# Expert outputs to two lanes and one sum at the end, and four experts' weights behind the first row loads

### Which function is being tuned?

```
x = x + attn(layernorm(x))                  # 32 heads of 128, decayed linear attention, RMS norm, gate, out_w
h = layernorm(x)
logits = h @ W_gate + b_gate                # 1024 x 8
top_idx = top_k(logits, 2)
y_all = relu(einsum("bsd,edh->bseh", h, W_e) + b_e)
x = x + mean(take_along_axis(y_all, top_idx), axis=2)
```

### Which lines change?

`out` is no longer filled with the residual ahead of the experts. Each row carries, beside its token number, the larger of its two slots; VectorE compares it with the end of the tile's expert's area, so that a row of the token's first expert goes to one half of a DRAM tensor `lanes` and that of its second to the other half (empty rows go to a spare part). GpSimd stores each tile there with a plain indirect scatter, three in flight, without the waits between experts. A row buffer is reloaded once its tile is transposed and its place taken. One lane is loaded into SBUF (`given[0]`) when the tiles of experts 0 to 6 have landed, and added to `xs`; the other (`given[1]`) is loaded tile by tile after the last scatter, added, and each sum is stored. The weights of experts 4 to 7 are loaded after the first seven row loads, and the later row loads come behind them on the same queue. Two warming matmuls are left out, and the preparation of blank rows is shorter. The diff, cut to its core:

```diff
-        LATE = 6
+        LATE = 4
...
-            def store(t):
-                sp.wait_ge(x2_ready, t + 1)
-                sp.dma_start(out[t * P:(t + 1) * P, :], xs[:, t, :]).then_inc(out_sent, 16)
...
             for e in range(LATE, EXPERTS):
                 expert(e)
-            for e in range(LATE, EXPERTS):
-                sp.wait_ge(we_in[e], 32)
-                sp.sem_inc(at_hand, 1)
             for n in range(AHEAD, SLOT_TILES):
+                if n == AHEAD + 5:
+                    for e in range(LATE, EXPERTS):
+                        sp.wait_ge(we_in[e], 32)
+                        sp.sem_inc(at_hand, 1)
                 at = nc.sync.value_load(slot_tile[0:1, n:n + 1], min_val=0, max_val=DUMMY + DUMMIES - 1)
-                sp.wait_ge(f_added[(n - AHEAD) % 3], 16 * landed(n - AHEAD))
+                sp.wait_ge(gt_turned, n - AHEAD + 1)
+                sp.wait_ge(goes_ready, n - AHEAD + 1)
                 sp.dma_start(rows[n % AHEAD][:, :], slots_at[at]).then_inc(rows_in[n % AHEAD], 16)
+
+            sp.wait_ge(order_ready, 2)
+            firsts = [nc.sync.value_load(first_lane[0:1, j:j + 1], min_val=16 * 2, max_val=16 * landed(SLOT_TILES - 1))
+                      for j in range(TURNS)]
+            for j in range(TURNS):
+                sp.wait_ge(f_added[j], firsts[j])
+            for k in range(2):
+                sp.dma_start(given[0][:, k * G1:(k + 1) * G1, :],
+                             lanes[LANE + TOKENS + k * HALF:LANE + TOKENS + (k + 1) * HALF, :].rearrange(
+                                 "(t p) h -> p t h", p=P)).then_inc(first_in, 16)
+            for n in range(SLOT_TILES - TURNS, SLOT_TILES):
+                sp.wait_ge(f_added[n % TURNS], 16 * landed(n))
+            for t in range(TILES):
+                sp.dma_start(given[1][:, t, :], lanes[LANE + t * P:LANE + (t + 1) * P, :]).then_inc(second_in[t], 16)
+            for t in range(TILES):
+                sp.wait_ge(sum_ready, t + 1)
+                sp.dma_start(out[t * P:(t + 1) * P, :], xs[:, t, :]).then_inc(out_sent, 16)
             sp.wait_ge(out_sent, 16 * TILES)
...
-            def add_rows(n):
-
-                counts = [nc.gpsimd.value_load(after[j][0:1, n:n + 1], min_val=16, max_val=16 * landed(n - j - 1))
-                          for j in range(min(n, 2))]
-                for j, count in enumerate(counts):
-                    pool.wait_ge(f_added[(n - j - 1) % 3], count)
-                if counts:
-                    pool.sem_inc(apart, 1)
-                if n >= 3:
-                    pool.wait_ge(f_added[n % 3], 16 * landed(n - 3))
-                pool.wait_ge(rows_in[n % AHEAD], 16 * (n // AHEAD + 1))
+            def give_rows(n):
+
+                if n >= TURNS:
+                    pool.wait_ge(f_added[n % TURNS], 16 * landed(n - TURNS))
+                pool.wait_ge(goes_ready, n + 1)
                 pool.wait_ge(relu_ready, n + 1)
                 nc.gpsimd.indirect_dma_start(
-                    out, bass.IndirectOffsetOnAxis(ap=rows[n % AHEAD][:, IDC:IDC + 1].bitcast(I32), axis=0),
-                    relu[n % 4][:, :], None, compute_op=ALU.add).then_inc(f_added[n % 3], 16)
-
-            pool.wait_ge(plan_ready, 2)
-            pool.wait_ge(order_ready, 2)
-            pool.wait_ge(out_sent, 16 * TILES)
+                    lanes, bass.IndirectOffsetOnAxis(ap=goes_to[:, n:n + 1], axis=0),
+                    relu[n % 4][:, :], None).then_inc(f_added[n % TURNS], 16)
+
             for n in range(SLOT_TILES):
-                add_rows(n)
-            for n in range(SLOT_TILES - 3, SLOT_TILES):
-                pool.wait_ge(f_added[n % 3], 16 * landed(n))
...
-                elif n == 0:
-                    act.wait_ge(out_sent, 16 * TILES)
...
+                dve.wait_ge(slot_ready, 2 * m + 1)
+                dve.wait_ge(ids_made, 1)
+                nc.vector.tensor_tensor(yacc[:, m * G2:(m + 1) * G2, IDC + 1], slots[:, m * G2:(m + 1) * G2, 0],
+                                        slots[:, m * G2:(m + 1) * G2, 1], ALU.max).then_inc(slot_ready, 1)
...
-                link(nc.vector.tensor_scalar(spare[:, :], which[:, :], EXPERTS - 0.5, None, ALU.is_gt))
-                for j in range(2):
-                    link(nc.vector.tensor_tensor(alike[j][:, j + 1:], which[:, j + 1:], which[:, 0:SLOT_TILES - j - 1],
-                                                 ALU.is_equal))
...
+                nc.vector.tensor_scalar(edge[:, :], slot_expert[:, :], float(AREA), float(AREA),
+                                        ALU.mult, ALU.add).then_inc(order_ready, 1)
+                link(nc.vector.tensor_tensor(leads[:, :], rc[:, LEAD:LEAD + LEADS],
+                                             ends[:, EXPERTS - 2:EXPERTS - 1].broadcast_to([P, LEADS]), ALU.is_lt))
+                link(nc.vector.tensor_scalar(leads[:, :], leads[:, :], 16.0, None, ALU.mult))
+                with nc.allow_low_precision(reason="sums of whole numbers below 2 ** 8"):
+                    nc.vector.tensor_reduce(first_lane[:, :], leads[:, :].rearrange("p (a j) -> p j a", j=TURNS), AX_X,
+                                            ALU.add).then_inc(order_ready, 1)
...
+                if n == 0:
+                    dve.wait_ge(order_ready, 2)
+                link(nc.vector.tensor_scalar(lower[:, n:n + 1], rows[n % AHEAD][:, IDC + 1:IDC + 2], edge[:, n:n + 1],
+                                             float(TOKENS), ALU.is_ge, ALU.mult))
+                nc.vector.scalar_tensor_tensor(goes_to[:, n:n + 1], rows[n % AHEAD][:, IDC:IDC + 1],
+                                               rc[:, SPARE + n % TURNS:SPARE + n % TURNS + 1],
+                                               lower[:, n:n + 1], ALU.max, ALU.add).then_inc(goes_ready, 1)
...
+            dve.wait_ge(first_in, 2 * 16)
+            for t in range(TILES):
+                nc.vector.tensor_tensor(xs[:, t, :], xs[:, t, :], given[0][:, t, :], ALU.add).then_inc(first_added, 1)
+            for t in range(TILES):
+                dve.wait_ge(first_added, t + 1)
+                dve.wait_ge(second_in[t], 16)
+                nc.vector.tensor_tensor(xs[:, t, :], xs[:, t, :], given[1][:, t, :], ALU.add).then_inc(sum_ready, 1)
...
-            keep_warm(11)
+            keep_warm(9)
```

More of the change, by code:

```diff
@@ L34 @@
 KVN = TILES - 1
+G2 = 2
 LAST = HEADS + 1
@@ L49 @@
 BASE = ENDS + EXPERTS * EXPERTS
-AFTER = BASE + EXPERTS
-UPPER = AFTER + 2 * SLOT_TILES
+IDS = BASE + EXPERTS
+SPARE = IDS + TILES
+TURNS = 3
+LEAD = SPARE + TURNS
+LEADS = (SLOT_TILES + TURNS - 1) // TURNS * TURNS
+UPPER = LEAD + LEADS
 RCOLS = UPPER + P
+LANE = TURNS * P
 class Phase:
@@ L115, in layer @@
         gh = [sb(f"gh{j}", [P, TOKENS], F32R) for j in range(2)]
-        gl = [sb(f"gl{j}", [P, TOKENS], F32R) for j in range(2)]
+        gl0 = sb("gl0", [P, TOKENS], F32R)
+        at_gl = here()
+        gl1 = sb("gl1", [P, TOKENS], F32R)
+        gl = [gl0, gl1]
         raw, wh, wl = [raw0, raw1], [wh0, wh1], [wl0, wl1]
         qT, kT, gT, qdT = [qT0, qT1], [kT0, kT1], [gT0, gT1], [qdT0, qdT1]
-        at_x = here()
         xs = sb("xs", [P, TILES, HID])
@@ L144, in layer @@
         blank = sb("blank", [P, ROW])
-        spare_ids = sb("spare_ids", [P, DUMMIES, ROW - IDC], I32)
         at_piece = here()
         piece = sb("piece", [P, HID])
+        at_piece_hi = here()
         piece_hi = sb("piece_hi", [P, HID], F32R)
@@ L169, in layer @@
         slot_tile = sb("slot_tile", [P, SLOT_TILES], I32)
-        spare = sb("spare", [P, SLOT_TILES])
-        alike = [sb(f"alike{j}", [P, SLOT_TILES]) for j in range(2)]
-        after = [sb(f"after{j}", [P, SLOT_TILES], I32) for j in range(2)]
+        leads = sb("leads", [P, LEADS])
+        first_lane = sb("first_lane", [P, TURNS], I32)
+        edge = sb("edge", [P, SLOT_TILES])
+        lower = sb("lower", [P, SLOT_TILES])
+        goes_to = sb("goes_to", [P, SLOT_TILES], I32)
         be = over("be", [P, EXPERTS, HID], early)
@@ L177, in layer @@
         xT = [over("xT0", [P, HC, P], at_sq), over("xT1", [P, HC, P], at_gt)]
-        gxh, gxl = ([over(f"{n}{j}", [P, HC, P], at_x + (2 * j + k) * 4 * HC * P, F32R) for j in range(2)]
-                    for k, n in enumerate(("gxh", "gxl")))
+        gxh = [over("gxh0", [P, HC, P], at_gl, F32R), over("gxh1", [P, HC, P], at_piece_hi, F32R)]
+        gxl = [over("gxl0", [P, HC, P], at_gl + 4 * HC * P, F32R), over("gxl1", [P, HC, P], at_piece, F32R)]
+        given = [over(f"given{k}", [P, TILES, HID], early + 4 * EXPERTS * HID + 4 * k * TILES * HID) for k in range(TOP_K)]
         rows = [over(f"rows{j}", [P, ROW], at_rows + 4 * (HID + 8) * j) for j in range(AHEAD)]
@@ L195, in layer @@
         slot_rows = slots_at.rearrange("n p c -> (n p) c")
+        lanes = nc.dram_tensor("lanes", (LANE + TOP_K * TOKENS, HID), F32).ap()
         x_in = [sem(f"x_in{t}") for t in range(TILES)]
@@ L266, in layer @@
         order_ready = sem("order_ready")
-        apart = sem("apart")
```

(65 more changed lines are left out.)

### What did one profiled run look like?

How to read it: one execution, slowest core, us unless ns; L and a number is a source line. 1 busy time by engine, 2 the same in 40 slices (tenths; PEclk the granted TensorE clock), 3 DMA queues, 4 the chain that set the end, 5 groups by cost and what they waited for, 6 DMA issues and landing times.

```text
span 1296.8 us, 21845 instructions
## 1 busy us (share of the span) xinstructions
PE 1256.8 (97%) x7352; PEld 1088.4 (84%) x7352; DVE 501.8 (39%) x1053; ACT 445.3 (34%) x914; POOL 287.5 (22%) x222
## 2 busy tenths in 40 slices
PE   5999999999999999999999999999999999998985
PEld 4898888989898888888898989888888989874764
DVE  6233334343434333343424343333334343483332
ACT  4333333333333333333333333333333333332222
POOL 3221122121222121122121122111122121213243
PEclk9999999999999999999999999999999999997988
DMA  8222221122222222221122222222221122299886
GB/s 286 86 86 86 86 67 56 65 85 85 85 85 85 69 85 85 85 66 61 59 85 85 85 85 85 69 85 85 85 69 57 61 85 86 70 349 323 219 147 95
DMA packets 53795, 131.75 MB, mean 102 GB/s; under 512 B 6592, under 2 KB 10816, under 8 KB 49408
## 3 DMA queue, kind: packets, MB, share of 16 engines
q1 hardware_dynamic: 49056, 120.78, 28.6%
q0 software_dynamic: 4704, 10.52, 4.5%
HBM read 83.13 MB, written 48.15 MB: 101 GB/s over the span
## 4 chain that ended last, share of the span: by engine, by line
PE 90%; DMA 4%; DVE 2%; issue 1%; POOLq 1%; ACT 0%; POOL 0%; SPq 0%; DVEq 0%
PE ps_proj L1166 14%; PE ps_proj L1168 14%; PE ps_proj L1167 14%; PE ps_vo L1166 9%; PE ps_vo L1168 9%; PE ps_vo L1167 9%; PE ps_o L1233 4%; PE ps_s L1192 4%; PE ps_o L1238 4%; PE ps_kv L1228 4%; PE ps_t L1190 2%; DMA out<-sq,rows 2%; DMA out<-relu,rows 1%; PE ps_t L1450 1%; DMA xs<-x 1%
## 5 line engine op out<-in xcount | busy, mean ns | idle before, releaser
L1166 PE MATMUL ps_proj<-xl,wh 128*128 128x512 f32 x768 | 324.3, 422 | 1.9 <-DVE xl L818 1.9
L1168 PE MATMUL ps_proj<-xh,wl 128*128 128x512 f32 x768 | 302.7, 394 | 0.0
L1167 PE MATMUL ps_proj<-xh,wh 128*128 128x512 f32 x768 | 300.4, 391 | 0.0
L581 ACT ACTIVATE kn<-ps_t,cst 128x128 f32<-128x128 f32 x210 | 77.3, 368 | 431.1 <-PE ps_t L1190 431.1
L859 DVE TENSOR_TENSOR pm<-ps_s,cst 128x128 f32<-128x128 f32 x240 | 70.0, 292 | 338.2 <-PE ps_s L1192 338.2
L456 POOL TENSOR_TENSOR qdT<-qT,cst 128x512 f32<-128x512 f32 x62 | 94.6, 1525 | 383.8 <-ACT qT L613 202.9
L1168 PEld LDWEIGHTS ps_proj<-xh,wl 128*128 128x128 f32 x768 | 144.5, 188 | 33.9
L1166 PEld LDWEIGHTS ps_proj<-xl,wh 128*128 128x128 f32 x768 | 145.6, 190 | 24.0 <-DVE xl L818 2.8
L1167 PEld LDWEIGHTS ps_proj<-xh,wh 128*128 128x128 f32 x768 | 145.8, 190 | 22.7
L1166 PE MATMUL ps_vo<-wl,xh 128*128 128x256 f32 x512 | 154.5, 302 | 0.0
L444 POOL TENSOR_TENSOR sqacc<-sqacc,sq 128x512 f32<-128x512 f32 x59 | 76.3, 1293 | 329.3 <-ACT sq L566 329.3
(11 more groups left out here) (200 smaller groups left out, 1926.2 us busy)
## 6 DMA issues: line engine op xcount, KB each, us to landing
raw<-weights SPq DMA_DIRECT2D x33, 1280.0 KB, 6.9
slots_at<-blank SPq DMA_DIRECT2D x64, 258.0 KB, 7.4
piece<-experts SPq DMA_DIRECT2D x32, 256.0 KB, 2.9
pieces_hi<-piece_hi SPq DMA_DIRECT2D x32, 256.0 KB, 2.0
pieces_lo<-piece_lo SPq DMA_DIRECT2D x32, 256.0 KB, 2.0
we<-pieces_hi SPq DMA_DIRECT2D x8, 1024.0 KB, 11.6
we<-pieces_lo SPq DMA_DIRECT2D x8, 1024.0 KB, 13.8
rows<-slots_at SPq DMA_DIRECT2D x23, 258.0 KB, 3.5
```

Of the source, the lines that this page charges most:

```text
L581: nc.scalar.activation(kn_sb[:, :], ps_t[:, 0:HD], ACT.Copy, scale=cst[prev][:, KD:KD + 1]).then_inc(kn_ready, 1)
L1166: nc.tensor.matmul(ps, stat[0], mov[1], start=first, stop=False)
L1167: nc.tensor.matmul(ps, stat[0], mov[0], start=False, stop=False)
L1168: return nc.tensor.matmul(ps, stat[1], mov[0], start=False, stop=last)
```

### How fast was the old version?

| what | value |
|---|---|
| median of 3 runs | 1298.03 us (1297.2 to 1298.73) |
| profiled execution, its span | 1298.58 us, 1296.8 us |
| TensorE matmul busy | 1256.8 us (97%) |
| VectorE, ScalarE, GpSimd busy | 39%, 34%, 22% |
| expert weights, 1024 KB loads, issue to landing | 11.6 and 13.8 us |
| rows<-slots_at, 258 KB, issue to landing | 3.5 us |
| a 256 KB store of a piece during the heads | 2.0 us |
| adding store of a tile, issue to landing (min, median, max) | 4.8, 5.3, 7.6 us |
| scatter of rows to the slots (min, median, max) | 6.5, 7.0, 9.7 us |
| stores of xs to out, 256 KB (min, median, max) | 8.3, 12.5, 19.3 us |

### What was expected?

The expert stage was taken as bound by TensorE as long as its rows are there. The terms -2.5 - 9.6 + 4.5 + 9.8 gave about +2 us, trimmed to +1: 1299 us, range 1292.5 to 1304.5.

### Faster or slower?

About level: a run takes 0.37% more time than it did.

The changed kernel takes 1304.24 us (median of 6 runs, 1302.8 to 1304.89) where the kernel before took 1298.99 us in the same rounds: a ratio of 1.0037, 95% interval [1.0026, 1.0049]. It is slower by 0.37%. The profiled span is 1302.7 us, 5.9 us longer than before.

The account below looks back on a forecast made before the run.

Parts of the forecast that it names:

- The rows come 2.5 us sooner: Start of the expert stage: first row load, freed of the stores and weights, 2.5 us sooner, transposes at about 1193.4.
- Lanes without order give back 9.6 us of TensorE's time: Expert stage, 23 tiles: without ordered adding stores holding back row buffers, 78 us instead of 87.6.
- The eighth row tile stalls TensorE by 3 to 4 us: Row tile 7, behind 8.4 MB of weights, lands at 1220.7 but is wanted at 1217: 3 to 4 us stall.
- The clock: TensorE after the stall for row tile 7: may run at a lower clock; stall term entered as +4.5 us.
- The end grows by 9.8 us: After TensorE's end: scatter 7.5 us, loads, sums and stores 11.5, exit about 4; 23 us instead of 13.2.
- The strongest way to the other side: Expert stage and end: row tile 7 in time, no stall, end's loads and stores overlap well: 1293.5 us.

### Why was the prediction right?

The main cause of the slower time is that the 8.4 MB of weights of experts 4 to 7 stand ahead of the row tiles from the eighth on in one queue. TensorE waited 11.2 us for the eighth row tile (of 128 rows) and ran the tile after it 2.5 us slower, 13.7 us in all. With only two experts behind the row loads the same kernel took 1292.75 us, and with all four but the next row loads put between them 1293.17 us, against 1304.24 us for the change; both are 0.36% and 0.35% faster than the kernel before, where the change is 0.37% slower. So the rest of the change (two lanes, row buffers released earlier, no stores of the residual ahead) is worth about 5 us, and the place of the weights costs about twice that in it. In the kernel before, the same move of the weights alone cost 0.38%. The cause is order in the queue, not a lack of bandwidth: from 1202 to 1222 the DMA engines moved 392 to 401 GB/s in the change and 394 to 400 GB/s with the row loads put between the weights.

The prediction was 1299 us, between 1292.5 and 1304.5; the measured 1304.24 lies just inside, on the side that was held the likeliest by a little (slower, 0.36). The mechanisms were all there, but the sizes of the terms were off and partly made up for each other. That the time lies inside the range is luck: with the stall at its measured size and the other terms as forecast, the sum would have been +11.4 instead of +2.2, some 1309 us and outside it.

- *The rows come 2.5 us sooner, because stores and two experts' weights no longer stand beside the scatters.* Right: 2.9 us. The DMA engines moved 204 GB/s instead of 401 in the 10 us before, and a scatter landed in 3.1 us (median) instead of 7.0. Either half is enough: with only the weights moved and the stores kept a scatter landed in 3.4 us and the transposes began at 1193.0, and with the stores gone but the weights of experts 4 and 5 loaded ahead as before they began at 1192.2.
- *Lanes without order give back 9.6 us of TensorE's time.* Right: 9.7 us. After the slow tile 16 tiles ran at 3.2 us without a stop. Another 2.3 us, which I had not counted, come from the first tile: it took 5.2 us instead of 7.5, at a granted clock of 1.00 where the kernel before had 0.76 and then 0.50. TensorE had stood for 1.47 us before it instead of 3.29. That is not the lanes' doing: with the row loads put between the weights TensorE stood for 2.56 us and the first tile took 7.6 us again, at 0.58.
- *The eighth row tile stalls TensorE by 3 to 4 us, 4.5 with the clock.* This is the term that was mis-sized: 13.7 us, a wait of 11.2 and 2.5 for the clock. I had the tile land at 1220.7 and wanted at 1217; it landed at 1225.7 and was wanted at 1214.5. The first error came from taking 400 GB/s from the first load on: from 1190.2 to 1225.7 the engines moved 12.5 MB at 351 GB/s in the mean (175 and 294 GB/s from 1190 to 1198), 4.3 us longer than at 400. The kernel before already showed such a start, with 262 and 293 GB/s from 1194 to 1202. The five scatters beside the loads, 1.3 MB, were within what I had allowed. The second error came from the faster first tile. A difference between two nearly equal times takes up all errors of both.
- *The clock.* While TensorE stood idle the granted clock fell to 0.50, its 1.2 GHz level, and was still there from 1226 to 1230, after the rows had come; from 1230 to 1234 it was 0.89, and the second tile after the wait took 3.2 us again. That cost 2.5 us, where I had counted about 1.
- *The end grows by 9.8 us.* Too large: 7.1. The plain scatter of the last tile landed in 2.94 us after it was issued, where the adding store had taken 4.8 to 7.6, so that 5.3 us passed from the last matmul to the last landing where I had counted 7.5; and from the last scatter's landing to the end of the span, loads, sums, stores and exit took 14.8 us (1287.9 to 1302.7) instead of 15.5.
- *The strongest way to the other side: the eighth tile in time, 1293.5 us.* This is what the two variants show, at 1292.75 and 1293.17 us, though the change as it was made did not come there.

The Trainium skill, on the page "DMA: Bandwidth & Descriptors" (section "Queues, rings and completion order"), says that on each DMA engine the descriptors of one queue are consumed in ring order. This case is in line with it: issued at 1211.96 behind the weights, the eighth row tile took 13.7 us to land, where the 16 row loads from it on took 3.0 us in the median; issued behind a quarter of the weights, it took 9.3 us and came 20 us sooner.

SyncE could not issue that load before 1211.96, 16 us after its buffer was free, because the weight loads ahead of it took up to 5.9 us each to be issued. That is the same full queue and hardly a second cause: from 1190.2 to 1225.7 the queue of SyncE's loads moved 11.1 MB, and seven row loads, eight weight loads and this one are 10.5 MB. Behind the same weights an earlier issue could have saved under 2 us (an estimate: 0.6 MB at 351 GB/s).

What stays open: by their ratios the two variants gained 9.5 and 9.3 us on the change, less than the 13.7 us that the wait and the slow tile cost in the trace. In the profiled run of the first the 23 tiles took 75.7 us instead of 89.6, so all of it came back there, and the span is 14.1 us shorter. In that of the second they took 78.1 us, 2.4 of it for the first tile at the lower clock, and the span is 10.2 us shorter. Runs of one variant spread over 4 us, and the granted clock of the whole run goes with it: the first variant took 1294.4 and 1294.7 us in its two runs at 0.986, and 1291.1 and 1291.4 us in its two at 0.990. Where in those runs the clock was lower is not shown.

### What carries over to other kernels?

When bulk loads and small, urgent loads go out on one queue, reckon when the first urgent load behind the bulk lands and when it is wanted, with the rate that the trace shows for the start of such a stretch and not its peak. If the two are close, put the urgent loads between the bulk ones: here that cost no bandwidth and was worth some 10 us. Prefetch depth counts from the issue: seven row tiles ahead covered 21.5 us, and four experts of weights, 8.4 MB, take 24 us at the 351 GB/s measured here.

### What did the runs show of the hardware that was not expected?

Issuing is not free when much is outstanding: with some megabytes of weights under way, one 1 MB load kept SyncE for 5.86 us, where the first of them took 0.49 us, and a 258 KB row load behind it was held back on the issuing engine before it was held back in the queue. The trace of the kernel before shows it too: one of its weight loads kept SyncE for 5.64 us at 1164.09. A plain indirect scatter of a 256 KB tile was issued in 0.96 us on GpSimd, and the last one (1.19 us to issue) landed in 2.94 us, where the adding form took 1.55 us to issue and at least 4.8 us to land. Beside other loads the plain form is slower: with the row loads put between the weights its two groups landed in 4.1 and 5.5 us in the median, hardly less than the 5.0 and 5.4 us of the adding form in the kernel before.
